# Causal attention on eight cores: P split into fp16 halves in rows and turned by DMA transposes, sums divided out behind the weighing

**Profiler page.** The page is one execution under the profiler, slowest core; times in us unless marked ns, Lnnn a source line. Parts: engine busy times, 40 slices in busy tenths (PEclk is TensorE's granted clock), DMA queues, the critical chain, the costliest instruction groups (busy, mean ns, idle before and its releaser), DMA issues.

```text
span 181.7 us, 3368 instructions; the slowest of 8 cores (179.6 to 181.7 us)
## 1 busy us (share of the span) xinstructions
PE 166.4 (92%) x1222; PEld 129.4 (71%) x1222; DVE 135.3 (74%) x482; ACT 110.9 (61%) x198; POOL 59.2 (33%) x51
## 2 busy tenths in 40 slices
PE   7299978799999999999999999999999899999872
PEld 5168934477877777777778789876778589989551
DVE  6165688996769999988878863889699996634452
ACT  2022658887668666765578582796587557864420
POOL 1000604843322229399992140311305131100000
PEclk9859999999999999999999999999999999999999
DMA  2982995060000000000000000000000000000000
GB/s 67 225 218 72 200 112 175 0 115 4 2 0 0 5 0 0 0 4 0 0 4 0 2 0 4 0 0 0 5 0 0 2 4 0 0 4 14 0 0 14
DMA packets 8791, 5.68 MB, mean 31 GB/s; under 512 B 4631, under 2 KB 7752, under 8 KB 8776
## 3 DMA queue, kind: packets, MB, share of 16 engines
q1 hardware_dynamic: 8544, 5.39, 13.3%
q10 hardware_dynamic: 232, 0.10, 0.3%
HBM read 4.29 MB, written 0.14 MB: 24 GB/s over the span
## 4 chain that ended last, share of the span: by engine, by line
PE 64%; DVE 25%; issue 5%; ACT 4%; DVEq 0%; ACTq 0%
PE turned L352 11%; PE summed L392 6%; PE scores L290 6%; PE scores L292 6%; PE scores L291 6%; PE summed L387 6%; PE summed L388 6%; DVE probs L308 5%; DVE probs_parts L368 5%; DVE g_parts L906 3%; PE scores L504 2%; PE scores L405 2%; PE feed_forward L405 2%; PE turned L792 2%; PE feed_forward L504 2%
## 5 line engine op out<-in xcount | busy, mean ns | idle before, releaser
L363 ACT ACTIVATE probs_parts<-turned 128x512 f16<-128x512 f32 (+1 forms) x72 | 40.6, 568 | 32.2 <-PE turned L352 31.9
L338 POOL TENSOR_SCALAR probs<-probs,recs 128x640 f32<-128x640 f32 (+11 forms) x24 | 33.3, 1386 | 63.9 <-DVE recs L331 63.8
L308 DVE TENSOR_SCALAR_CACHE_REDUCE probs<-scores 128x512 f32<-128x512 f32 (+4 forms) x72 | 40.9, 569 | 16.8 <-PE scores L292 16.0
L368 DVE SCALAR_TENSOR_TENSOR probs_parts<-turned,probs_parts 128x512 f16<-128x512 f32 (+1 forms) x72 | 46.9, 655 | 2.1 <-ACT probs_parts L363 2.0
L326 ACT ACTIVATE probs<-probs,minus_max,scales 128x640 f32<-128x640 f32 (+11 forms) x24 | 36.1, 1505 | 4.7 <-DVE chunk_max_scaled L319 4.6
L352 PE MATMUL turned<-id,probs 128*128 128x128 f32 x252 | 38.4, 273 | 0.0
L352 PEld LDWEIGHTS turned<-id,probs 128*128 128x128 f32 x252 | 30.8, 141 | 8.9 <-POOL probs L338 0.3
L387 PE MATMUL summed<-probs_parts,x_key_parts 128*128 128x256 f16 x136 | 33.6, 273 | 1.3 <-DVE g_parts L906 1.3
L388 PE MATMUL summed<-probs_parts,x_key_parts 128*128 128x256 f16 x136 | 33.6, 273 | 0.0
L290 PE MATMUL scores<-x_channel_parts,g_parts 128*128 128x512 f16 (+3 forms) x80 | 27.8, 348 | 2.0 <-DVE chunk_max L310 1.3
L392 PE MATMUL summed<-probs_parts,x_key_parts 128*128 128x256 f16 x136 | 26.7, 273 | 1.2 <-DVE probs_parts L368 1.0
(11 more groups left out here) (177 smaller groups left out, 223.5 us busy)
## 6 DMA issues: line engine op xcount, KB each, us to landing
x_channels<-in_xt SPq DMA_DIRECT2D x4, 256.0 KB, 7.5
w_ffn<-in_wffn SPq DMA_DIRECT2D x1, 560.0 KB, 4.4
wq_t<-in_wqt SPq DMA_DIRECT2D x2, 256.0 KB, 4.8
pairs<-in_wkt SPq DMA_DIRECT2D x4, 128.0 KB, 5.9
wv_t<-in_wvt SPq DMA_DIRECT2D x1, 512.0 KB, 5.7
pairs<-in_wp SPq DMA_DIRECT2D x2, 256.0 KB, 5.7
band<-bias_lines SPq DMA_DIRECT2D x2, 72.0 KB
x_own_channels<-in_xqt SPq DMA_DIRECT2D x1, 128.0 KB, 6.2
```

What stands on the lines that cost most here:

```text
L308: last = v.tensor_scalar(dst, src, 1.0, -BIG, ALU.mult, ALU.max, accum_out=most)
L338: pool.tensor_scalar(p, p, recs[:, unit:unit + 1], 2.0 ** 15, ALU.mult, ALU.mult).then_inc(norm_done, 1)
L363: act.activation(parts[:, n % HRING, 0, 0:w], t_bank[n % TRING][:, 0:w], ACT.Copy).then_inc(hi_done, 1)
L368: v.scalar_tensor_tensor(parts[:, n % HRING, 1, 0:w], t_bank[n % TRING][:, 0:w], 1.0, parts[:, n % HRING, 0, 0:w], ALU.mult, ALU.subtract) ...
```

**Timings so far.**

| what | value |
|---|---|
| time of the kernel, median of 3 (lowest to highest) | 183.39 us (183.07 to 185.12) |
| span of the profiled execution, slowest of 8 cores | 181.7 us (cores: 179.6 to 181.7) |
| TensorE busy | 166.4 us, 92% |
| VectorE busy | 135.3 us, 74% |
| ScalarE busy | 110.9 us, 61% |
| GpSimd busy | 59.2 us, 33% |
| granted TensorE clock from 20 us to 165 us | 1.00 of full speed |
| low halves on VectorE (L368) | 46.9 us |
| high halves on ScalarE (L363) | 40.6 us |
| weighing matmuls (L387 to L392), first to last start | 34.1 to 160.3 us |
| DMA engines, mean busy share from 50 to 165 us | 0.02 or less |

**Reference program.**

```python
# x: 2048 tokens x 128 channels; 16 heads of 64
scores = einsum(q, k) * scale + bias[None]          # bias by distance, clipped at 16
scores = where(causal, scores, -inf)
w = softmax(scores, axis=-1)
out = einsum('bhts,bhsd->bhtd', w, v) @ Wp + bp
x = layernorm(x + out)
x = layernorm(x + ffn_fp4(x))                       # blockwise FP4 of x, hidden and weights
```

**Modification.** P is not turned by TensorE any more. After the exponential, whose maximum is now 2^15, ScalarE writes the high fp16 half of the rows of P (`unit_high`) and GpSimd the low half, or VectorE for six of the 32 units (`unit_low`). SyncE issues a DMA transpose for each half of each group of up to 8 tiles (`turn_group`): 52 groups, 104 transposes, 544 tiles of 128x128. Weighing runs by unit, with moving operands of 128 columns, and high and low halves are separate steps. The division by the sums comes behind the weighing: TensorE spreads the reciprocals of four units over a bank (`spread_recs`), ScalarE copies them (`keep_spread`), and VectorE multiplies the weighed sums by them (`keep_sums`). The four banks for scores are two more than before. The maximum of a unit takes two instructions in place of one.

```diff
+SRING = 4
+LEAD, LEAD_FIRST = 56, 20
+EXP_LAG, REC_LAG, VECTOR_LAG = 1, 5, 5
+SUM_LAG, SPREAD_LAG = 2, 1
+QUAD = 4
+HI_STEP, LO_STEP, GROUP = 4, 8, 8
+FRING, RRING, TRING = 48, 48, 48
+TURNS = 12
+LOW_VECTOR = [2, 6, 10, 14, 18, 22]
...
+def events():
+
+    out, issued, done, n = [], 0, 0, 0
+    for k, (u, part, tiles) in enumerate(STEPS):
+        while n < len(SCORES) and issued < 3 * min(LEAD, LEAD_FIRST + done // 3) + done:
+            issued += 3 * score_chunks(SCORES[n][0])[SCORES[n][1]][1] // P
+            out.append(("scores", n))
+            n += 1
+        out.append(("step", k))
+        done += (2 - part) * len(tiles)
...
-        def unit_normalise(pool, unit):
-
-            s, hg = divmod(unit, HG)
-            pool.wait_ge(rec_done, unit + 1)
-            p = p_cols(s, hg, 0, P * (ORDER[s] + 1))
-            pool.tensor_scalar(p, p, recs[:, unit:unit + 1], 2.0 ** 15, ALU.mult, ALU.mult).then_inc(norm_done, 1)
...
-                    last = pe.transpose(t_bank[n % TRING][:, col:col + P], p_cols(s, hg, P * j, P), id32[:])
...
-            act.activation(parts[:, n % HRING, 0, 0:w], t_bank[n % TRING][:, 0:w], ACT.Copy).then_inc(hi_done, 1)
...
-            v.scalar_tensor_tensor(parts[:, n % HRING, 1, 0:w], t_bank[n % TRING][:, 0:w], 1.0, parts[:, n % HRING, 0, 0:w],
-                                   ALU.mult, ALU.subtract).then_inc(lo_done, 1)
...
+        def unit_high(act, u):
+
+            act.wait_ge(exp_done, u + 1)
+            if R_BEFORE[u] is not None:
+                low_wait(act, R_BEFORE[u])
+                for group in groups_of(R_BEFORE[u]):
+                    turned_wait(act, 0, GROUP_NO[group])
+            for _, a, b in groups_of(u):
+                col, w = P * a, P * (b - a)
+                act.activation(row_cols(u, 0, col, w), p_cols(u, col, w), ACT.Copy).then_inc(hi_done, 1)
+
+        def unit_low(engine, u):
+
+            if R_BEFORE[u] is not None:
+                for group in groups_of(R_BEFORE[u]):
+                    turned_wait(engine, 1, GROUP_NO[group])
+            for _, a, b in groups_of(u):
+                col, w = P * a, P * (b - a)
+                engine.wait_ge(hi_done, GROUP_NO[u, a, b] + 1)
+                engine.tensor_tensor(row_cols(u, 1, col, w), p_cols(u, col, w), row_cols(u, 0, col, w),
+                                     ALU.subtract).then_inc(lo_done[low_owner(u)], 1)
+
+        def turn_group(sp, group, part):
+
+            u, a, b = group
+            k = groups_of(u).index(group)
+            if part == 0:
+                sp.wait_ge(hi_done, GROUP_NO[group] + 1)
+            else:
+                sp.wait_ge(lo_done[low_owner(u)], LOWS[u] - len(groups_of(u)) + k + 1)
+            if TILE_AT[u] + b > TRING:
+                sp.wait_ge(step_done[part], steps_through(part, TILE_AT[u] + b - 1 - TRING))
+            at = (TILE_AT[u] + a) % TRING
+            sp.dma_start_transpose(turned[:, part, at:at + b - a, :],
+                                   row_cols(u, part, P * a, P * (b - a))).then_inc(turned_in[part][GROUP_NO[group] % TURNS], 16)
...
+            at = P * place_of(u)
+            out = u_bank[b % 2][:, at:at + P]
+            for j in tiles:
+                moving = turned[:, part, (TILE_AT[u] + j) % TRING, :]
+                last = pe.matmul(out, xk16[:, 0, j, :], moving, start=part == j == 0, stop=part == 1 and j == blocks_of(u) - 1)
+                if part == 0:
+                    last = pe.matmul(out, xk16[:, 1, j, :], moving, start=False, stop=False)
+            last.then_inc(step_done[part], 1)
+
+        def keep_sums(v, b):
+
+            v.wait_ge(spread_rd, b + 1)
+            v.wait_ge(step_done[1], steps_through(1, TILE_AT[QUAD * b + QUAD] - 1))
+            first, second = sorted({UNITS[u][0] for u in range(QUAD * b, QUAD * b + QUAD)})
+            dst = summed[:, first // TB, :, :].rearrange("p h (s r) -> p s h r", r=QB)[:, first % TB:second % TB + 1:second - first]
+            v.tensor_tensor(dst, u_bank[b % 2][:].rearrange("p (s h r) -> p s h r", s=2, h=H),
+                            spread[:].rearrange("p (s h r) -> p s h r", s=2, h=H), ALU.mult).then_inc(u_done, 1)
```

More of the change, by code:

```diff
@@ L9 @@
+import math
 from contextlib import ExitStack
@@ L51, with blocks_of, score_chunks @@
 TB = NS // 2
[L52 to L63, removed]
+UNITS = [(s, hg) for s in range(TB) for hg in range(HG)] + [
+    (s, hg) for a, b in zip(range(TB, TB + 4), range(TB + 4, NS)) for hg in range(HG) for s in (a, b)]
+NU = len(UNITS)
+SRING = 4
[7 more added lines that the diff above has]
+LOW_VECTOR = [2, 6, 10, 14, 18, 22]
+LN_TOP = 15 * math.log(2.0)
+def blocks_of(u):
+    return ORDER[UNITS[u][0]] + 1
+def score_chunks(u):
+    blocks = blocks_of(u)
     first = (blocks - 1) % 4 + 1
@@ L66, in score_chunks @@
     return [(P * a, P * (b - a)) for a, b in zip(cuts, cuts[1:])]
[L69 to L76, removed]
+SCORES = [(u, k) for u in range(NU) for k in range(len(score_chunks(u)))]
 SCORE_NO = {x: n for n, x in enumerate(SCORES)}
-TURN_NO = {x: n for n, x in enumerate(TURNS)}
 def evac_parts(n):
-    s, hg, k = SCORES[n]
-    chunks = score_chunks(s)
+    u, k = SCORES[n]
+    chunks = score_chunks(u)
     col, w = chunks[k]
@@ L89, in evac_parts @@
     return ([(col, w - band, None)] if w > band else []) + [(col + w - band, band, BAND - band)]
-EVACS, MAXES = [0], []
+EVACS = [0]
 for _n in range(len(SCORES)):
     EVACS.append(EVACS[-1] + len(evac_parts(_n)))
[L95 to L114, removed]
@@ L117, in events, with groups_of @@
-def events():
[L119 to L122, removed]
+MAXES = [sum(len(evac_parts(SCORE_NO[u, k])) for k in range(len(score_chunks(u)))) for u in range(NU)]
+TILE_AT = [sum(blocks_of(x) for x in range(u)) for u in range(NU + 1)]
+def groups_of(u):
+    n = blocks_of(u)
+    parts = -(-n // GROUP)
+    cuts = {n * k // parts for k in range(parts + 1)} | {k for k in range(1, n) if (TILE_AT[u] + k) % TRING == 0}
+    cuts = sorted(cuts)
+    return [(u, a, b) for a, b in zip(cuts, cuts[1:])]
@@ new lines, with steps_of @@
+GROUPS = [g for u in range(NU) for g in groups_of(u)]
+GROUP_NO = {g: n for n, g in enumerate(GROUPS)}
+def steps_of(group):
+    u, a, b = group
+    return [(u, part, list(range(c, min(c + size, b)))) for part, size in ((0, HI_STEP), (1, LO_STEP)) for c in range(a, b, size)]
+STEPS = [x for g in GROUPS for x in steps_of(g)]
+FIRST_STEP = [next(n for n, x in enumerate(STEPS) if x[0] == u) for u in range(NU)]
+LAST_STEP = [max(n for n, x in enumerate(STEPS) if x[0] == u) for u in range(NU)]
+HALF_STEP = LAST_STEP[NU // 2 - 1]
@@ new lines, in steps_through, with place @@
+def steps_through(part, tile):
+    return 1 + max(k for k, (u, _, tiles) in enumerate(x for x in STEPS if x[1] == part) if TILE_AT[u] + tiles[0] <= tile)
+def place(room):
+    at, before, cur = [], [], 0
+    for u in range(NU):
+        w = blocks_of(u)
+        cur = 0 if cur + w > room else cur
+        before.append(max((m for m in range(u) if at[m] < cur + w and cur < at[m] + blocks_of(m)), default=None))
+        at.append(cur)
+        cur += w
+    return at, before
+F_AT, F_BEFORE = place(FRING)
@@ new lines, with low_owner @@
+R_AT, R_BEFORE = place(RRING)
+def low_owner(u):
+    return 1 if u in LOW_VECTOR else 0
+LOWS = [sum(len(groups_of(x)) for x in range(u + 1) if low_owner(x) == low_owner(u)) for u in range(NU)]
+def events():
+    out, issued, done, n = [], 0, 0, 0
[6 more added lines that the diff above has]
+        done += (2 - part) * len(tiles)
@@ L123, in events, with unit_ends @@
     return out
 EVENTS = events()
-def unit_ends(lag, first_lag):
+STEP_EVENT = {n: k for k, (kind, n) in enumerate(EVENTS) if kind == "step"}
+def unit_ends(lag):
     at = {}
     for k, (kind, n) in enumerate(EVENTS):
[L133 to L136, removed]
-    return at
@@ L140 @@
[L140 to L152, removed]
+        if kind == "scores" and SCORES[n][1] == len(score_chunks(SCORES[n][0])) - 1:
+            u = SCORES[n][0]
+            at.setdefault(min(k + lag, STEP_EVENT[FIRST_STEP[u]] - 1), []).append(u)
@@ new lines, in unit_ends @@
+    return at
+EXP_AT, REC_AT, LOW_AT = unit_ends(EXP_LAG), unit_ends(REC_LAG), unit_ends(VECTOR_LAG)
+SUM_AT = {LAST_STEP[QUAD * b + QUAD - 1] + SUM_LAG: b for b in range(NU // QUAD) if LAST_STEP[QUAD * b + QUAD - 1] + SUM_LAG < len(STEPS)}
+SPREAD_AT = {FIRST_STEP[QUAD * b + QUAD - 1]: b for b in range(NU // QUAD)}
+WVP_AT = {4: 0, 7: 1, 10: 2, 13: 3}
+G_HIGH_AT, G_LOW_AT = {1: [4], 3: [5], 7: [6], 9: [7]}, {2: [4], 4: [5], 8: [6], 12: [7]}
+WT_AT = {48: 0, 56: 1, 64: 2}
+W_VECTOR_AT = {8: 0, 10: 1, 20: 2}
@@ L153 @@
+W_POOL_AT = {8: 0, 10: 1, 11: 2, 12: 3}
+STAGES = [("attend", 5), ("stats_x", 1), ("root_x", 0), ("norm_x", 6), ("most_x", 1), ("scale_x", 0), ("magic_x", 0), ("round_x", 6),
+          ("turn_x", 4), ("keep_x", 0), ("gate", 8), ("silu", 0), ("open", 6), ("up", 3), ("gated", 0), ("most_hid", 1),
```

(176 more changed lines are left out.)

85 lines of the change are left out of this document (34 added, 51 removed).

**Outcome.** Run time went up by 11.5%.

The changed kernel takes 205.34 us (median of 5 executions, 204.59 to 206.16), the kernel before 183.74 us beside it. The ratio is 1.115, with a 95% interval from 1.107 to 1.122: it is 21.6 us slower.

What follows compares the result with a forecast made beforehand. The prediction took TensorE, 92% busy, to bound the attention stage before, and three resources at 100 to 115 us each after. Stage 9 us shorter, start 1 us later: 183.4 - 9 + 1 = 175 us, between 163 and 194 us.

Steps and rivals of the forecast that it cites:

- TensorE gets shorter, from 126 to 105 us of work in the stage: Attention stage: without fp32 transposes (30 us) but with weighing matmuls at 53 us in place of 44.5, TensorE needs about 105 us.
- The matmuls of 128 columns: Weighing: 816 matmuls of 128 columns at 0.065 us each, 53 us, in place of 408 of 256 columns, 44.5 us.
- The DMA engines need 100 us: Turning of P in the attention stage: 544 tiles at 0.18 us each take the 16 DMA engines about 100 us.
- Issuing costs 89 us if it goes by tiles, 135 us if by instructions: SyncE's queue: 104 transposes of 5 tiles on average, from 1.3 us for one issue, cost 89 or 135 us.
- the stage at 117 us: Attention stage, first to last weighing matmul: 117 us, 9 less than 126, with three resources each needing 100 to 115 us.
- The rival named on the other side: SyncE: each transpose costs 1.3 us whatever its size, 135 us for 104; kernel about 194 us; 0.30 for slower by over 1%.
- The stage starts 1 us later: Start of the attention stage: 1 us later than before, added to the kernel's time.
- GpSimd's 55 us for low halves: GpSimd's subtraction, 2.1 us for 1024 columns: about 55 us for its 205 tiles, less than the time it has.

**Why the prediction was wrong.**

The main cause: each DMA transpose costs SyncE's queue about 1.2 us, whether it turns one tile or eight, and the change issues 104 of them one after the other on that one queue. 104 x 1.24 = 129 us; with the 0.09 us between one and the next, ten that took 1.5 to 2.4 us, and two transposes of keys in the same queue it is 151 us, for a stage that took 126 us before. 24 issues more, with the same tiles, took the kernel from 205.3 to 236.1 us, 1.28 us each; 30 fewer took it to 192.1 us; 52 fewer, with high and low halves in one transpose, took it to 188.2 us. With 298 of the 544 tiles turned by the 104 transposes it still took 200.9 us.

Point by point, with the forecast of 175 us in a range of 163 to 194 us:

- **TensorE gets shorter, from 126 to 105 us of work in the stage: right in size.** The fp32 transposes are gone. With high and low halves in one transpose and the same matmuls, TensorE was busy for 147.9 us where it was 166.4 us before, and this at a lower granted clock (0.94 in place of 0.98). The matmuls of 128 columns were put at 0.065 us and took 0.055 us in the trace. The Trainium skill, page "TensorE: Matmul & The Clock Gate", section "Back-to-back issue gap", states about 81 ns for a sustained stream of such matmuls; this trace, at full clock, disagrees with 55 ns, and the measurement decides.
- **The DMA engines need 100 us: near (110 us in the trace), and not what sets the end.** In the window from 90 to 110 us they were 0.85 busy in the changed kernel, and cutting this to 0.43 left TensorE's progress there the same. The whole kernel gained 4.4 us by it.
- **Issuing costs 89 us if it goes by tiles, 135 us if by instructions, SyncE was put among the resources that need 100 to 115 us, and the stage at 117 us: this is the step that failed.** The forecast took a value between two readings of which only one held. One transpose of 8 tiles took 1.3 us in the trace of the kernel before, and it was no evidence for a cost by tiles; a transpose of one tile took 1.18 us. Going by instructions, 129 us alone is longer than the 126 us that the stage took before, and no faster engine can undo that. The Trainium skill, page "DMA: Bandwidth & Descriptors", section "Issuing engines are not separate DMA queues", says of the sequencer's time to initiate a DMA that it "is usually small relative to the DMA itself". For these transposes it was not: 110 us of the DMA engines over 104 transposes are 1.06 us each, and a transpose landed 2.8 us after its issue (median), beside 1.24 us of SyncE.
- **The rival named on the other side (issue cost fixed, 194 us, 0.30 for slower): its mechanism was the right one, and its size was too small.** It took 135 us for the transposes and so for the stage. Their lengths alone added up to 137 us, but the times between them, 11 us in all, and the two key transposes in the same queue, 2.7 us, were left out. Waits for data were not what it lacked: of the 151 us they are 2. The weighing took 148 us, and the kernel 205 us.
- **The stage starts 1 us later: wrong.** The first weighing matmul started at 31.7 us in place of 34.1.
- **GpSimd's 55 us for low halves: right in size (59.5 us), wrong in its weight.** That it has the time does not say that it is there in time. Its work on the feed-forward weights stood ahead of low halves. In the changed kernel that was hidden (204.5 us with the weight work cut away), but with 52 issues it was worth 9.2 us (188.2 to 178.9 us). That last kernel, with that work left out, is the only one that was faster than the kernel before, by 2.5%, and the kernel before still had that work.

What is left open: the changed kernel with the issues spread over two queues was not tried, so that its gain is not known. How much of the loss is TensorE's lower clock, 0.87 to 0.95 on the cores in place of 0.98 to 1.00, is not known either; a starved TensorE goes with it in every kernel here.

**What to carry to other kernels.**

When work moves to DMA, count the instructions first and the bytes second: multiply the number of issues on one queue by the distance from start to start of two such issues in the trace, and compare it with the stage, before any engine's busy time. Here two key transposes in 2.58 us gave 1.3 us, and 104 of them 134 us, for a stage of 126. An issuing queue has no row in a table of busy time, so look for it in the timeline, as one long run of back-to-back issues, and trust that more than a list of waits where semaphores count. One issue that covers two results (a layout in which both lie side by side) can be worth more than any balance between the engines, even though the first result then waits for the second.

**What the runs showed of the hardware.**

- A DMA transpose from SBUF to SBUF held SyncE's queue 1.18 us for 1 tile of 128x128 fp16 and 1.29 us for 8 (medians), and 1.8 to 2.5 us for 16 (tenth percentile to median). Up to 8 tiles it is nearly all fixed cost, about 0.015 us a tile; beyond that the length grows faster. Between two such issues passed 0.09 us.
- Each packet of 16 KB of the instruction queue that came within the stage fell on an issue of 1.5 us or more in the changed kernel. That the one causes the other is not shown.
- The 16 DMA engines spent 110 us on 544 tiles, 0.20 us a tile.
- Half the columns took half the time: 0.055 us from start to start for fp16 matmuls of 128 columns with a weight load each, 0.11 us for 256.
- The mean granted TensorE clock of the cores was 0.98 to 1.00 in the kernel before and 0.92 to 0.96 in the kernel with joined transposes, where TensorE was 80% busy and not 92%. Part of what a starved TensorE loses may thus be lost in its clock; no run here parts the two.
